# Local attention: order of a tick, the place of the softmax normalisation, and the layout of the attention output

### Which function is being tuned?

```python
h = shift_token(x)
q, k, v = jnp.split(h @ wqkv, 3, axis=-1)        # 8 heads of 64
q, k = rotary_xpos(l2norm(q) * qs, l2norm(k) * ksc)
sim = jnp.einsum('bhwid,bhwjd->bhwij', bq * 8.0, bk)   # windows of 64, keys: this window and the one before
attn = jax.nn.softmax(jnp.where(mask, -big, sim), axis=-1)
o = jnp.einsum('bhwij,bhwjd->bhwid', attn, bv)
x = x + o @ wo
...                                              # shift, layernorm, gated GELU feed-forward, residual
```

### What does the change do?

In a tick, TensorE now projects q and k first, then turns the scored tile, makes v, scores, projects the attention output out, turns the weights and applies them. The softmax weights are divided by their sum on GpSimd before they are turned (`scale`), where VectorE scaled the attention output before. The product with v has its operands exchanged, so the output comes out turned in `bank_vo`; ScalarE copies it to `attnT`, and TensorE's four transposes (`ot`) and the buffer `attn` are gone. ScalarE and VectorE follow the new order.

```diff
@@ -693,7 +693,6 @@
         total = sb("total", [P, G, HEADS])
         inv_total = sb("inv_total", [P, G, HEADS])
         probT = sb("probT", [P, HEADS, P])
-        attn = sb("attn", [P, 2, HEADS * D])
         attnT = sb("attnT", [P, 2, PAIRS, P])
         h1s = sb("h1s", [P, G, P])
         edge = sb("edge", [1, 3, 64])
@@ -747,8 +746,8 @@
         pt_ready = sem("pt_ready")
         probT_ready = sem("probT_ready")
         o_ready = sem("o_ready")
-        attn_ready = sem("attn_ready")
-        ot_ready = sem("ot_ready")
+        inv_total_seen = sem("inv_total_seen")
+        scaled = sem("scaled")
         attnT_ready = sem("attnT_ready")
         y_ready = sem("y_ready")
         h1_ready = sem("h1_ready")
@@ -846,6 +845,13 @@
                     pool.tensor_tensor(rows, rows, inv_norm[:].unsqueeze(2).broadcast_to([P, 2 * HEADS, D]), ALU.mult)\
                         .then_inc(unit_ready, 1)
 
+                def scale(a):
+                    pool.wait_ge(inv_total_ready, a.t + 1)
+                    pool.sem_inc(inv_total_seen, 1)
+                    part = prob[:, a.j % 2, :, :]
+                    pool.tensor_tensor(part, part, inv_total[:, a.j, :].unsqueeze(2).broadcast_to([P, HEADS, P]), ALU.mult)\
+                        .then_inc(scaled, 1)
+
                 def deviations(a):
                     pool.wait_ge(means_ready, G * a.g + G)
                     pool.sem_inc(var_eps_ready, 1)
@@ -876,6 +882,8 @@
 
                 def ticks(step, depth):
                     for r in range(G):
+                        if turned := tile(step, r, PT, depth):
+                            scale(turned)
                         if last := tile(step, r, 1, depth):
                             unit_rows(last)
                         if r == 1 and (ffn := group(step, FFN, depth)):
@@ -924,7 +932,7 @@
 
                 def values(a):
                     if known(a.t, OT):
-                        pe.wait_ge(attn_ready, a.t - OT + 1)
+                        pe.wait_ge(attnT_ready, a.t - OT + 1)
                     elif a.t:
                         pe.wait_ge(v_out, a.t)
                     pe.matmul(bank_vo, hT[:, a.j * P:(a.j + 1) * P], w_v[a.depth][:], start=True, stop=True).then_inc(v_ready, 1)
@@ -956,7 +964,7 @@
                     m.then_inc(s_ready, 1)
 
                 def pt(a, ups):
-                    pe.wait_ge(exp_ready, a.t + 1)
+                    pe.wait_ge(scaled, a.t + 1)
                     if known(a.t, 1):
                         pe.wait_ge(probT_ready, a.t)
                     if ups:
@@ -973,25 +981,20 @@
                     if own:
                         pe.wait_ge(v_out, own.t + 1)
                     else:
-                        pe.wait_ge(attn_ready, a.t)
-                    for s in range(HEADS):
+                        pe.wait_ge(attnT_ready, a.t)
+                    for p in range(PAIRS):
                         for w in range(2):
-                            head = 2 * (s % PAIRS) + s // PAIRS
-                            m = pe.matmul(bank_vo[64 * w:64 * w + 64, head * D:(head + 1) * D],
-                                          probT[:, s, 64 * w:64 * w + 64], (v_mix, v)[w][:, a.j, head * D:(head + 1) * D],
-                                          start=True, stop=True, skip_group_check=True)
+                            for h in range(2):
+                                m = pe.matmul(bank_vo[64 * h:64 * h + 64, p * P + 64 * w:p * P + 64 * w + 64],
+                                              (v_mix, v)[w][:, a.j, (2 * p + h) * D:(2 * p + h + 1) * D],
+                                              probT[:, h * PAIRS + p, 64 * w:64 * w + 64],
+                                              start=True, stop=True, skip_group_check=True)
                     m.then_inc(o_ready, 1)
 
-                def ot(a):
-                    pe.wait_ge(attn_ready, a.t + 1)
+                def project(a):
+                    pe.wait_ge(attnT_ready, a.t + 1)
                     if known(a.t, 1):
                         pe.wait_ge(h1_ready, a.t)
-                    for s in range(PAIRS):
-                        m = pe.transpose(bank_ty[:, s * P:(s + 1) * P], attn[:, a.j % 2, s * P:(s + 1) * P], c.ident[:])
-                    m.then_inc(ot_ready, 1)
-
-                def project(a):
-                    pe.wait_ge(attnT_ready, a.t + 1)
                     for s in range(PAIRS):
                         m = pe.matmul(bank_ty[:, 0:P], attnT[:, a.j % 2, s, :], w_o[a.depth][:, s, :],
                                       start=(s == 0), stop=(s == PAIRS - 1))
@@ -1032,8 +1035,16 @@
                         own, turned, out = tile(step, r, 0, depth), tile(step, r, PT, depth), tile(step, r, OT, depth)
                         scored = tile(step, r, TQ, depth)
                         ffn, ending = group(step, FFN, depth), group(step, DOWN, depth)
+                        if own:
+                            qk(own, ffn if r == 3 else None)
                         if scored:
                             tq(scored)
+                        if r == 3 and ffn:
+                            up(ffn, 2)
+                        if own:
+                            values(own)
+                        if scored:
+                            scores(scored)
                         if out:
                             if r == 0 and own and known(step, 1):
                                 pe.wait_ge(hT_ready, own.g + 1)
@@ -1041,29 +1052,13 @@
                                 pe.wait_ge(out_ready, ending.g + 1)
                             if r == 3 and ffn:
                                 pe.wait_ge(zT_ready, ffn.g + 1)
-                            ot(out)
-                        if own:
-                            qk(own, ffn if r == 3 else None)
-                        if r == 3 and ffn:
-                            up(ffn, 2)
-                        if out:
                             project(out)
-                        if scored:
-                            scores(scored)
-                        if r == 3:
-                            if own:
-                                values(own)
-                            if turned:
-                                pt(turned, ffn)
-                            if ahead := group(step, -1, depth):
-                                if out:
-                                    pe.wait_ge(h1_ready, out.t + 1)
-                                t1(ahead)
-                        else:
-                            if turned:
-                                pt(turned, None)
-                            if own:
-                                values(own)
+                        if turned:
+                            pt(turned, ffn if r == 3 else None)
+                        if r == 3 and (ahead := group(step, -1, depth)):
+                            if out:
+                                pe.wait_ge(h1_ready, out.t + 1)
+                            t1(ahead)
                         if r == 2 and ffn:
                             t3(ffn, out)
                         if r == 0 and ending:
@@ -1122,8 +1117,8 @@
                     act.activation(probT[:].rearrange(flat), bank_pt[:].rearrange(flat), ACT.Copy).then_inc(probT_ready, 1)
 
                 def attention_out(a):
-                    act.wait_ge(ot_ready, a.t + 1)
-                    act.activation(attnT[:, a.j % 2, :, :].rearrange(flat), bank_ty, ACT.Copy).then_inc(attnT_ready, 1)
+                    act.wait_ge(o_ready, a.t + 1)
+                    act.activation(attnT[:, a.j % 2, :, :].rearrange(flat), bank_vo, ACT.Copy).then_inc(attnT_ready, 1)
 
                 def t3(a):
                     act.wait_ge(t3_ready, a.g + 1)
@@ -1143,27 +1138,21 @@
                         if r == 3 and ffn:
                             gates(ffn, 0)
                             gates(ffn, 1)
-                        if scored:
-                            heads(scored)
                         if out := tile(step, r, OT, depth):
                             attention_out(out)
                         if own:
                             squares(own)
-                        if r == 3:
-                            if ffn:
-                                gates(ffn, 2)
-                                act.preload_act_table(ACT.Exp)
-                            if own:
-                                values(own)
-                            if turned:
-                                turned_out(turned)
-                            if ahead := group(step, -1, depth):
-                                columns(ahead)
-                        else:
-                            if turned:
-                                turned_out(turned)
-                            if own:
-                                values(own)
+                        if scored:
+                            heads(scored)
+                        if r == 3 and ffn:
+                            gates(ffn, 2)
```

(21 more changed lines are left out.)

### What does the profiler show before the change?

How to read it: one execution, slowest core, us unless ns; L and a number is a source line. 1 busy time by engine, 2 the same in 40 slices (tenths; PEclk the granted TensorE clock), 3 DMA queues, 4 the chain that set the end, 5 groups by cost and what they waited for, 6 DMA issues and landing times. The chain is left out here.

```text
span 3870.0 us, 78199 instructions
## 1 busy us (share of the span) xinstructions
PE 3286.9 (85%) x29124; PEld 2096.2 (54%) x29124; DVE 2134.3 (55%) x4332; ACT 2102.9 (54%) x3388; POOL 1493.1 (39%) x1220
## 2 busy tenths in 40 slices
PE   6599998678888888669999999999995888888885
PEld 4222223445566665436666666666663556656563
DVE  4100002377777777455555555555555877777774
ACT  2499997245555555345555555555552455555552
POOL 1100000165666656223333333333332766666661
PEclk9799999899999999889999999999997999999998
DMA  1122221111111111000000000000002111111111
GB/s 32 24 38 39 36 39 21 59 32 32 28 33 32 34 30 30 12 12 9 5 6 7 6 7 6 7 5 8 5 7 66 31 33 30 31 33 29 31 30 31
DMA packets 124411, 95.80 MB, mean 25 GB/s; under 512 B 80448, under 2 KB 100544, under 8 KB 123968
## 3 DMA queue, kind: packets, MB, share of 16 engines
q1 hardware_dynamic: 122784, 89.41, 10.5%
q10 hardware_dynamic: 1440, 3.80, 0.3%
HBM read 22.90 MB, written 2.10 MB: 6 GB/s over the span
## 5 line engine op out<-in xcount | busy, mean ns | idle before, releaser
L1724 POOL TENSOR_SCALAR e<-e,inv 128x768 f32<-128x768 f32 (+7 forms) x512 | 375.1, 745 | 845.2 <-DVE inv L1620 845.2
L1689 ACT ACTIVATE e<-e,nmax 128x768 f32<-128x768 f32 (+7 forms) x512 | 396.2, 774 | 434.5 <-DVE e L1615 432.0
L867 POOL TENSOR_TENSOR rot<-cosine,sine 128x1024 f32<-128x1024 f32 x128 | 301.8, 2358 | 592.1 <-DVE sine L1202 592.1
L530 ACT ACTIVATE e<-slot 128x1024 f32<-128x1024 f32 x512 | 472.5, 1093 | 38.1 <-PE slot L466 38.1
L1615 DVE TENSOR_SCALAR_CACHE_REDUCE e<-slot 128x768 f32<-128x768 f32 (+7 forms) x512 | 375.6, 753 | 161.5 <-PE slot L1525 161.5
L1536 PE MATMUL slot<-ident,e 128*128 128x128 f32 x2304 | 354.7, 281 | 32.6 <-DVE eT L1608 28.3
L874 POOL TENSOR_TENSOR inv_norm<-floored,minus_half 128x16 f32<-128x16 f32 x128 | 374.1, 2922 | 10.6
L1519 PE MATMUL slot<-key,q 64*128 64x512 f32 (+3 forms) x1536 | 317.2, 518 | 38.2 <-DVE e L1615 36.9
L1608 DVE COPY eT<-slot 128x512 f32<-128x512 f32 (+3 forms) x384 | 237.7, 619 | 149.7 <-PE slot L1536 149.7
L1536 PEld LDWEIGHTS slot<-ident,e 128*128 128x128 f32 x2304 | 251.6, 141 | 113.2 <-issue 47.8
L1549 PE MATMUL slot<-eT,v 128*64 128x128 f32 x4608 | 307.9, 278 | 0.0
(11 more groups left out here) (158 smaller groups left out, 6367.1 us busy)
## 6 DMA issues: line engine op xcount, KB each, us to landing
v_mix<-v SPq DMA_DIRECT2D x256, 128.0 KB, 2.3
w_qkv<-in_causal_w_dram SPq DMA_DIRECT2D x32, 192.0 KB
query<-q_hi SPq DMA_DIRECT2D x128, 32.0 KB
keys<-q_hi SPq DMA_DIRECT2D x128, 32.0 KB
query<-q_lo SPq DMA_DIRECT2D x128, 32.0 KB
keys<-q_lo SPq DMA_DIRECT2D x128, 32.0 KB
hs<-H SPq DMA_DIRECT2D x32, 128.0 KB
h1s<-H SPq DMA_DIRECT2D x32, 128.0 KB
```

Of the source, the lines that this page charges most:

```text
L530: act.activation(e[n % E_RING][:], c.slots[n % RING][:].rearrange(flat), ACT.Exp, scale=2 * SCALE).then_inc(e_ready, 1)
L867: pool.tensor_tensor(rot[:, a.j, :, :].rearrange(flat), cosine[:], sine[:], ALU.add).then_inc(rot_ready, 1)
L1689: act.activation(part, part, ACT.Exp, bias=nmax[:, n, h:h + 1], scale=-1.0, accum_out=total[:, n, h:h + 1]).then_inc(e_ready, 1)
L1724: pool.tensor_scalar(part, part, inv[:, n, h:h + 1], 1.0, ALU.mult, ALU.mult).then_inc(scaled, 1)
```

### How long did it take before?

| what | value |
| --- | --- |
| time, median of 3 (lowest, highest) | 3870.0 us (3862.85, 3882.05) |
| profiled execution, its time and its span | 3871.83 us, 3870.0 us |
| busy in 3300-3500 us, in the second call: TensorE, VectorE, ScalarE, GpSimd | 174.19, 144.28, 104.71, 124.80 us of 200 |
| granted TensorE clock there, as a share of full speed | 0.97 |
| VectorE, scaling of the attention output (line 1227), mean of one | 675 ns |
| GpSimd, inverse norms by a power (line 874), mean of one | 2924 ns |

### Did it help?

The kernel now needs 3.7% less time.

The kernel after takes 3724.72 us (3723.46 to 3732.07) against 3870.66 us before: a ratio of 0.9625, with a 95% interval of 0.9597 to 0.9652, so 145.9 us less. The predicted time was 3745 us, within 3655 to 3835.

A forecast was written before the change was run, and what follows sets the result against it. TensorE's in-order work with its holes was taken to bound the local layers: 5.7 us gained less 1.8 us charged is 3.9 us a group, times 32 = 125 us, so 3870 - 125 = 3745 us, between 3655 and 3835.

The forecast's parts named there:

- TensorE's order and its holes: Local layers' steady groups: TensorE, busy 87% of a 50.4 us group, sets the time by its in-order work and idle holes.
- a steady group: Four tiles in the local layers' calls, 32 groups in all: 5.7 us gained less 1.8 us charged, 3.9 us saved each.
- the gain credited to the transposes: TensorE's output transposes (line 990) and the idle ahead of them go: 1.42 us a tile, 5.7 us a group.
- the order as part of the same gain: Projecting q and k first lets ScalarE's squares and VectorE's rotation start earlier; no size of its own, counted within the 5.7 us.
- A term too large: TensorE's values product waits for ScalarE's whole 1.02 us copy: about 0.9 us more in two of four ticks, 1.8 us a group.
- GpSimd's multiply: New 128x1024 multiply on GpSimd, 1.90 us, counted as nothing: 4.6 us of idle a tile, result needed only near tick's end.
- The strongest rival: Multiply queues behind inverse norms, weights' transposes wait all 1.90 us: 0.5 us lost in 128 tiles, about 3935 us; slower 0.07.

### Why was the prediction right, and where its sum was wrong?

The time came out 20 us below the forecast of 3745 us, faster as forecast and inside the range, because the right kind of time was counted: TensorE's order and its holes set the time, and a steady group lost 4.4 us where 3.9 us were forecast. The division of the gain was wrong, and that the number came so close is in good part luck, as terms that were too large, too small or left out cancel.

**The main cause.** The main cause is the order of the tick: with it alone, the transposes and VectorE's scaling left in, the kernel took 3741.2 us against 3871.4 us, 130 of the 146 us. In the old order TensorE began each tick with two steps that need VectorE's last work. The turn of q and k goes into a bank that is free once VectorE has subtracted the row tops from the scores before, and the turn of the output needs the output that VectorE has scaled. TensorE waited 44.4 us (40.9 of them for the tops) and 46.1 us a call ahead of these steps, while the q and k product, which needs neither, stood behind. The new order puts that product first; with the order alone 0.8 us and 1.9 us of the two waits are left. The Trainium skill, "PSUM — Partial Sum Buffer", section "Engine vs sequencer instructions", says that matmuls start and complete in program order. The trace agrees: of the 90.5 us of those two waits 2.7 us are left where only the order was changed.

**Step that failed: the gain credited to the transposes.** The prediction took the transposes of the output and the wait ahead of them, 1.42 us a tile or 182 us in 128 tiles, as what the change saves, and the order as part of the same gain. On top of the new order, the transposes' removal and GpSimd's scaling add only 16 us, 0.13 us a tile (3741.2 to 3724.7 us). In the old order they give 102 us, 0.80 us a tile, with the wait for the scaled output gone there too. The two parts overlap by 86 us (130 + 102 - 146), and each is worth what the other has left.

**Where the transposes' work went.** In the new order the four transposes stand in a hole in which TensorE would wait for ScalarE to copy k out. Taking them away leaves the hole: the wait ahead of the scores is 33.7 us a call in the kernel after, and 10.8 us in the same order with the transposes in place. The prediction had no such term.

**A gain left out.** The wait for the row tops, 40.9 us a call before, was not in the sum at all. It stays at 41.9 us when the output is made turned in the old order, and falls to 0.8 us with the new order alone.

**A term too large.** The prediction charged 0.9 us more in two ticks of four, 0.45 us a tile, for the wait between the turned weights and their use, since the v product no longer stands there. It rose from 34.3 to 44.2 us a call, 0.15 us a tile. Before, TensorE already waited there in 50 of 64 tiles, in 32 of them for ScalarE's copy of v; after, it waits in 50 of 64 for the copy of the turned weights. Too large a gain from the transposes on one side, and the wait for the row tops left out and too large a charge here on the other, partly cancel.

**GpSimd's multiply.** It was counted as nothing, as GpSimd has idle time. With it left out the kernel took 3704.1 us, so it costs 21 us, most likely in part by VectorE products that it holds up; that part was not measured by itself. The strongest rival, that the turn of the weights queues behind GpSimd for all 1.90 us of it, did not come about: TensorE waits 2.3 us a call for it.

**Why one engine's order was not enough.** Rotating earlier on VectorE alone made the kernel 18 us slower (3889.4 us), since the squares it then waits for come from a q and k product late in TensorE's tick, and the residual comes later. Putting the q and k product first while the projection stays right behind the transposes saved only 34 us: the projection then waited 67.9 us a call for ScalarE's copy of the output. With the new order alone, where the scores stand between, it waits 8.7 us for that copy, although ScalarE makes it later still in its own order. So the order pays only with other products between a step and the copy that its user waits for.

### What carries over to other kernels?

In a software pipeline, write down for each engine which step of a tick waits for the last result of the tick before, and put a step that needs none of it ahead; then look at what stands between a product and the copy that its user waits for. Two edits that each shorten the same wait do not add: time each alone, since here 130 and 102 us made 146 us. Work that stands where its engine would wait anyway costs little, and removing it gains little: here four transposes of 0.60 us left a wait of 0.59 us.

### What did the runs show of the hardware that was not expected?

**A VectorE instruction held up by a GpSimd one.** In the kernel after, a group's four z products take 2.74 us at a place where they run beside GpSimd's sum of the rotated halves; before, four took 1.11 us. Timeline of VectorE, then of GpSimd, kernel after:

```profile
3241.60 2.74 DVE L1230 TENSOR_SCALAR z<-h1s,means,inv_dev 128x128 f32<-128x128 f32 x4
3244.26 1.21 DVE L1207 TENSOR_REDUCE total<-prob 128x8 f32<-128x1024 f32 x1
```

```profile
3241.10 2.37 POOL L873 TENSOR_TENSOR rot<-cosine,sine 128x1024 f32<-128x1024 f32 x1
```

The first of these four began 0.50 us after the sum, took 1.95 us and ended 0.08 us behind it; the other three took 0.34 to 0.35 us. In the whole kernel after, 28 z products began during such a sum, and every one ended 0.08 to 0.09 us behind its end. Of the 64 in the second call the median is 342 ns and the longest 2286 ns. In the kernel without the multiply they average 355 ns, against 678 ns after. The Trainium skill, "SBUF — State Buffer", section "Summary: rules for kernel authors", says that of a VectorE operation in a two-port mode and a GpSimd operation the second to issue is blocked until the first ends. The trace agrees for z beside the sum; no run shows which mode z runs in. It does not agree beside GpSimd's power on 128x16 (2.92 us): in the kernel before, 112 z products began and ended within one, and took 334 to 344 ns. The subtraction of the row tops, which reads PSUM, stays at 1225 ns before and after. A GpSimd instruction added to a busy schedule can so move others and cost VectorE time in a place that no semaphore shows.

**The clock.** In some ticks of the kernel before the granted clock fell after TensorE had waited. Busy time by stretch, kernel before (columns: stretch, its length, busy us and instructions of TensorE, its weight loads, VectorE, ScalarE and GpSimd, granted clock, share of DMA, GB/s):

```profile
3304.00:3321.00 17.00, 14.58 (x121) 8.91 (x116) 10.25 (x14) 10.39 (x13) 7.53 (x5) 1.00 0.12 28
3321.00:3326.00 5.00, 4.03 (x15) 3.19 (x16) 2.84 (x4) 2.63 (x4) 4.82 (x2) 0.66 0.08 17
```

In the second stretch, partly at the lower level of 1.2 GHz, eight transposes took 1.69 us against 1.09 us later, and the tick 12.1 us against 10.43 us in an undisturbed one; TensorE had waited 0.7 us and 1.1 us just before. Over 3100-3600 us the mean granted clock is 0.98 before, and 1.00 both after and in the kernel before with the q and k product put first. The groups of the latter, about 50.3 us, are no shorter than an undisturbed one of before, 50.38 us, while four groups of before in a row (3212-3419 us) take 207.0 us, 51.8 us each. So a part of its 34 us may be clock given back, and a part of the 146 us as well; no run separates it. It can hardly be the larger part of the 146 us: the group of 50.38 us before and that of 45.98 us after both ran at 1.00, and their difference times 32 groups is, as an estimate, 141 us.
